# Clearing beside the ranking, searches first in each ranking turn, and keys by source scattered in a later stage

**Trace summary.** One profiled execution on the slowest core, in us unless ns is written; L12 is line 12 of the kernel. 1 busy time (PEld: TensorE's weight loads), 2 busy tenths in 40 slices (PEclk: granted clock), 3 DMA queues, 4 the chain that ended last, 5 costly groups with the idle time before them and its releaser, 6 DMA issues. The chain is left out here.

```text
span 4686.1 us, 64167 instructions
## 1 busy us (share of the span) xinstructions
PE 3598.1 (77%) x17336; PEld 2831.8 (60%) x17336; DVE 2788.7 (60%) x7595; ACT 1681.1 (36%) x3980; POOL 2001.1 (43%) x1837
## 2 busy tenths in 40 slices
PE   2565898878878399999599995999322537699985
PEld 1454566647766288888488884777211335578874
DVE  5446776657766377676466664888444435545553
ACT  0232643337768222221011112555343023345553
POOL 0562465547755255553233325776476634400000
PEclk5896999987779799999799997999655777899995
DMA  7103454446642322221111115665354756600019
GB/s 292 64 4 57 125 146 129 127 131 176 186 124 90 107 61 69 65 66 51 58 37 37 36 29 190 225 225 184 117 168 153 249 144 186 177 0 0 0 45 286
DMA packets 425784, 541.07 MB, mean 115 GB/s; under 512 B 72747, under 2 KB 367606, under 8 KB 425468
## 3 DMA queue, kind: packets, MB, share of 16 engines
q1 hardware_dynamic: 346077, 323.32, 21.4%
q0 software_dynamic: 79520, 215.56, 17.0%
HBM read 322.97 MB, written 215.73 MB: 115 GB/s over the span
## 5 line engine op out<-in xcount | busy, mean ns | idle before, releaser
L1679 DVE SCALAR_TENSOR_TENSOR l2e_M<-psum,coef,l2e_M 128x256 f32<-128x256 f32 x1332 | 581.1, 479 | 283.5 <-PE psum L1581 257.5
L1581 PE MATMUL psum<-l2e_Bhigh,l2e_gThigh 128*128 128x512 f32 x1480 | 581.0, 393 | 10.1 <-DVE l2e_M L1679 10.1
L1581 PE MATMUL psum<-l2e_Blow,l2e_gThigh 128*128 128x512 f32 x1480 | 577.7, 390 | 0.0
L1581 PE MATMUL psum<-l2e_Bhigh,l2e_gTlow 128*128 128x512 f32 x1480 | 577.1, 390 | 0.0
L1613 ACT ACTIVATE l2e_gThigh<-psum 128x512 fp32r<-128x512 f32 x74 | 44.2, 598 | 897.8 <-PE psum L1557 897.8
L1542 POOL TENSOR_TENSOR l2e_Mlow<-l2e_M,l2e_Mhigh 128x512 fp32r<-128x512 f32 x74 | 95.5, 1290 | 629.0 <-ACT l2e_Mhigh L1630 629.0
L1005 PE MATMUL psum<-l_W,l_aggT 128*128 128x256 f32 x1184 | 325.7, 398 | 0.0
L1581 PEld LDWEIGHTS psum<-l2e_Bhigh,l2e_gThigh 128*128 128x128 f32 x1480 | 278.8, 188 | 68.5 <-DVE l2e_M L1679 12.6
L1581 PEld LDWEIGHTS psum<-l2e_Bhigh,l2e_gTlow 128*128 128x128 f32 x1480 | 278.4, 188 | 58.5
L1581 PEld LDWEIGHTS psum<-l2e_Blow,l2e_gThigh 128*128 128x128 f32 x1480 | 278.6, 188 | 55.5
L872 POOL DMA_INDIRECT l_G<-sums,sorted_rec x222 | 239.8, 1080 | 142.7 <-PE psum L992 94.5
(11 more groups left out here) (440 smaller groups left out, 9289.4 us busy)
## 6 DMA issues: line engine op xcount, KB each, us to landing
sums<-R SPq DMA_DIRECT2D x148, 256.0 KB
node_sums<-zero SPq DMA_DIRECT2D x1, 18944.0 KB
dense_sums<-zero SPq DMA_DIRECT2D x1, 18944.0 KB
na_X<-in_x SPq DMA_DIRECT2D x37, 512.0 KB, 4.9
x<-na_X SPq DMA_DIRECT2D x37, 512.0 KB, 3.6
node_sums<-l2e_res SPq DMA_DIRECT2D x74, 256.0 KB, 2.2
nd_X<-x SPq DMA_DIRECT2D x37, 512.0 KB, 3.4
x<-nd_X SPq DMA_DIRECT2D x37, 512.0 KB, 3.3
```

Source lines behind the costliest of these rows:

```text
L1581: ins = nc.tensor.matmul(C.bank[1 + (i + 2 * par) % 4][:, :], gT[x][:, par, 2 * j + h, :], B[y][:, h, 2 * p:2 * p + 2, :].rearrange("p b d ...
L1679: ins = nc.vector.scalar_tensor_tensor(out=out, in0=bank, scalar=c, in1=out, op0=ALU.mult, op1=ALU.add)
```

**Old kernel.**

| what | value |
|---|---|
| median of three executions | 4695.76 us |
| the profiled execution's own time | 4687.59 us |
| its span | 4686.1 us, 64167 instructions |
| mean granted clock of TensorE, as a share of full speed | 0.858 |
| PE, DVE, ACT, POOL busy | 3598.1, 2788.7, 1681.1, 2001.1 us |
| PE L1581, three groups of matmuls of the two relational layers | 581.0, 577.7, 577.1 us |
| POOL L1542, idle before it, until ScalarE's `l2e_Mhigh` | 629.0 us |
| POOL L1514, DMA_INDIRECT x148 | 140.8 us, mean 951 ns |

**Task.**

```python
edge_index = jnp.stack([src, dst])
h = jnp.maximum(_layernorm(x), 0.0)     # L0: 4 convolutions over the edges, then a product
x = x + _L0_gnn_ref(h, edge_weight, ..., edge_index)
h = jnp.maximum(_layernorm(x), 0.0)     # L1: pruned weights, messages masked by their norm, locks
x = x + _L1_gnn_ref(h, edge_index, edge_weight, node_lock, W, b)
h = jnp.maximum(_layernorm(x), 0.0)     # L2: two relational layers, 10 bases, time decay
x = x + _L2_gnn_ref(h, basis1, ..., src, dst, edge_type_240)
h = jnp.maximum(_layernorm(x), 0.0)     # L3: sums by src and by dst, then two products
x = x + _L3_gnn_ref(h, edge_attr_256, edge_index, ...)

# every layer gathers rows by src and sums them by dst:
msg = h[src] * edge_weight[:, None]
agg = jax.ops.segment_sum(msg, dst, num_segments=N)
# only L3 also sums by src:
node_new = segment_sum(node2edge, src) + segment_sum(node2edge, dst)
```

**Patch.** The four clearing transfers move from the first block to the ranking block. In the ranking, VectorE takes `find` before `table` in each turn, and GpSimd scatters each record once, by destination. The scatter into `rec_s` is made in the second relational layer from the sorted records, two per step. Both columns of keys by source are loaded at the start of `nodes_l2`, and the tables made of them move from `sort_tables` to the start of `l3_edges`.

```diff
@@ index_nodes, first block, SyncE
-                sp.wait_ge(blank, 1)
-                sp.dma_start(sums[0:EP, 1:3, :]..., zero...).then_inc(filled, 16)
-                sp.dma_start(sums[ZROW:ZROW + 1, 1:3, :]..., zero[0:1, :]).then_inc(filled, 16)
-                sp.dma_start(dense[0:NP, :]..., zero...).then_inc(filled, 16)
-                sp.dma_start(rec_s[EP:EP + 1, :], zero[0:1, 0:REC].bitcast(I32)).then_inc(filled, 16)
@@ index_nodes, ranking block, SyncE
+                (the same five lines)
                 sp.wait_ge(filled, 64)
@@ ranking block, ScalarE, VectorE and GpSimd
-                    nc.scalar.activation(rank[:, s, :], value[:, r, 0:2], ACT.Copy)
+                    nc.scalar.activation(rank[:, s, :], value[:, r, 0:1], ACT.Copy)
-                walk(NC, [(3, table), (5, find)])
+                walk(NC, [(5, find), (3, table)])
-                    for k, table in enumerate((rec_d, rec_s)):
-                        nc.gpsimd.indirect_dma_start(out=table, out_offset=...(ap=rank[:, s, k:k + 1], axis=0), in_=recs[:, s, :], ...)
+                    nc.gpsimd.indirect_dma_start(out=rec_d, out_offset=...(ap=rank[:, s, :], axis=0), in_=recs[:, s, :], ...)
-                pool.wait_ge(put, 16 * 2 * NC)
+                pool.wait_ge(put, 16 * NC)
@@ sort_tables
-                sp.dma_start(skey[:, :], rec_s[0:EP, R_SRC].rearrange("(c p) -> p c", p=P), ...).then_inc(keyed, 16)
-                sp.dma_start(nkey[:, :], rec_s[1:EP + 1, R_SRC].rearrange("(c p) -> p c", p=P), ...).then_inc(keyed, 16)
...
-                (6 links on the keys by source, 4 matmuls, 9 links for their carry and edges)
@@ l2_edges, second layer, GpSimd
-                    walk(n, [(0, gather), (1, join), (4, low)], 4)
+                    def put_keys(s, r):
+                        for j in range(KC):
+                            nc.gpsimd.indirect_dma_start(out=rec_s, out_offset=edge_index(C, s * KC + j, R_RANKS),
+                                                         in_=C.rec[:, s * KC + j, :], in_offset=None).then_inc(keys_put, 16)
+                    walk(n, [(0, gather), (1, join), (4, low), (5, put_keys)], 4)
+                    pool.wait_ge(keys_put, 16 * KC * n)
@@ nodes_l2, SyncE, ahead of its loads
+                for keys, row in ((C.skey, 0), (C.nkey, 1)):
+                    sp.dma_start(keys[:, :], rec_s[row:EP + row, R_SRC].rearrange("(c p) -> p c", p=P), ...).then_inc(C.keyed, 16)
@@ l3_edges, VectorE, ahead of its steps
+                dve.wait_ge(C.keyed, 32)
+                (9 links that make src_keys and dense_row)
+                dve.wait_ge(ends, 1)
+                (9 links that make carry[1] and dense_fix)
@@ l3_edges, TensorE, ahead of its steps
+                pe.wait_ge(sorted_by_src, 3)
+                (4 matmuls that bring out the first and last keys of the chunks)
```

More of the change, by code:

```diff
@@ L201, in index_nodes @@
         recs = m.sb("recs", [P, NC, REC], I32)
-        rank = m.sb("rank", [P, NC, 2], U32)
+        rank = m.sb("rank", [P, NC, 1], U32)
         rld, numbered = m.sem("fields_loaded"), m.sem("edges_numbered")
@@ L309, in _ @@
             def _(sp):
+                sp.wait_ge(blank, 1)
+                sp.dma_start(sums[0:EP, 1:3, :].rearrange("(c p) k d -> p c (k d)", p=P),
+                             zero[:, :].rearrange("p (o x) -> p o x", o=1).broadcast_to([P, NC, 2 * D])).then_inc(filled, 16)
+                sp.dma_start(sums[ZROW:ZROW + 1, 1:3, :].rearrange("o k d -> o (k d)"), zero[0:1, :]).then_inc(filled, 16)
+                sp.dma_start(dense[0:NP, :].rearrange("(t p) d -> p t d", p=P),
+                             zero[:, 0:D].rearrange("p (o d) -> p o d", o=1).broadcast_to([P, NT, D])).then_inc(filled, 16)
+                sp.dma_start(rec_s[EP:EP + 1, :], zero[0:1, 0:REC].bitcast(I32)).then_inc(filled, 16)
                 sp.wait_ge(filled, 64)
@@ L402, in scatter @@
                     pool.wait_ge(packed, s + 1)
-                    for k, table in enumerate((rec_d, rec_s)):
-                        nc.gpsimd.indirect_dma_start(
-                            out=table, out_offset=bass.IndirectOffsetOnAxis(ap=rank[:, s, k:k + 1], axis=0),
-                            in_=recs[:, s, :], in_offset=None).then_inc(put, 16)
+                    nc.gpsimd.indirect_dma_start(out=rec_d, out_offset=bass.IndirectOffsetOnAxis(ap=rank[:, s, :], axis=0),
+                                                 in_=recs[:, s, :], in_offset=None).then_inc(put, 16)
                 walk(NC, [(0, scatter)])
-                pool.wait_ge(put, 16 * 2 * NC)
+                pool.wait_ge(put, 16 * NC)
 def rows(table, s, k):
@@ L472, in apply, with sort_tables @@
         return ins
-def sort_tables(nc, C, A, rec_d, rec_s, wK, wsum_d):
+def sort_tables(nc, C, A, rec_d, wK, wsum_d):
     with ExitStack() as ctx:
         m = Mem(nc, ctx)
-        keycol = m.sb("keycol", [P, 2, NC])
+        keycol = m.sb("keycol", [P, NC])
         shared = m.sb("shared", [P, NC])
         row0 = m.sb("row0", [P, P])
[L483 to L487, removed]
+        spare = m.sb("spare_row", [P, NC])
+        last_key = m.sb("last_key", [P, 1])
+        fix = m.sb("fix", [P, 1])
         decay = m.sb("decay", [P, NC]); dmax = m.sb("dmax", [P, 4]); now = m.sb("now", [P, 1])
@@ L494, in sort_tables @@
         wput, wback = m.sem("w_put"), m.sem("w_back")
-        loaded, keyed, cast, shown, made = (m.sem(x) for x in ("rec_loaded", "src_keys_loaded", "rec_cast", "keys_shown", "same_made"))
-        by_src = m.sem("src_steps")
+        loaded, cast, shown, made = (m.sem(x) for x in ("rec_loaded", "rec_cast", "keys_shown", "same_made"))
         ends, fixed, timed, expd = (m.sem(x) for x in ("chunk_ends", "fix_steps", "decay_steps", "decay_exp"))
@@ L503, in _ @@
                 sp.dma_start(now[:, :], A["now"].broadcast_to([P, 1])).then_inc(loaded, 16)
[L504 to L507, removed]
                 sp.wait_ge(wsteps, 11)
@@ L520, in _ @@
                 dve.wait_ge(loaded, 32)
-                nc.vector.tensor_copy(keycol[:, 0, :], C.rec[:, :, R_DST]).then_inc(cast, 1)
+                nc.vector.tensor_copy(keycol[:, :], C.rec[:, :, R_DST]).then_inc(cast, 1)
                 nc.vector.tensor_copy(C.weight[:, :], C.rec[:, :, R_W].bitcast(F32)).then_inc(cast, 1)
@@ L544, in _ @@
                 link0(nc.vector.memset(wsum[:, :], 0.0))
-                link0(nc.vector.memset(edge[:, 1:2], -1.0))
                 parts_of(nc, dve, link0, C.weight[:, :], wrest[:, :], [wparts[:, k, :] for k in range(3)])
@@ L570, in compare @@
                     dve.wait_ge(shown, s + 1)
-                    nc.vector.tensor_scalar(C.same_d[:, s * P:(s + 1) * P], C.bank[r][:, 0:P], keycol[:, 0, s:s + 1], None, ALU.is_equal, ALU.add,
+                    nc.vector.tensor_scalar(C.same_d[:, s * P:(s + 1) * P], C.bank[r][:, 0:P], keycol[:, s:s + 1], None, ALU.is_equal, ALU.add,
                                             accum_out=shared[:, s:s + 1]).then_inc(made, 1)
                 walk(NC, [(0, compare)], 4)
[L575 to L588, removed]
                 n = [0]
@@ L596, in _ @@
                 dve.wait_ge(ends, 1)
[L597 to L611, removed]
+                link2(nc.vector.tensor_copy(last_key[0:NC, :], C.bank[6][0:NC, 0:1]))
+                link2(nc.vector.scalar_tensor_tensor(out=C.carry[0][0:NC, :], in0=C.bank[5][0:NC, 0:NC], scalar=last_key[0:NC, 0:1],
+                                                     in1=C.upper[0:NC, 0:NC], op0=ALU.is_equal, op1=ALU.mult))
+                link2(nc.vector.tensor_scalar(fix[0:NC, :], C.part[0:NC, :], float(P), -1.0, ALU.mult, ALU.add))
+                link2(nc.vector.tensor_tensor(C.fix_row[0][0:NC, :], fix[0:NC, :], C.bank[6][0:NC, 1:2], ALU.add))
                 n = [0]
@@ L645, in show @@
                         pe.wait_ge(made, s - 3)
-                    nc.tensor.transpose(C.bank[r][:, 0:P], keycol[:, 0, s:s + 1].broadcast_to([P, P]), C.ident[:, :]).then_inc(shown, 1)
+                    nc.tensor.transpose(C.bank[r][:, 0:P], keycol[:, s:s + 1].broadcast_to([P, P]), C.ident[:, :]).then_inc(shown, 1)
                 def sum_weights(s, r):
@@ L654, in sum_weights @@
                         ins.then_inc(wsummed, 1)
-                pe.wait_ge(wparted, 8)
+                pe.wait_ge(wparted, 7)
                 walk(NC, [(0, show), (4, sum_weights)], 4)
                 pe.wait_ge(made, NC)
[L658 to L666, removed]
+                nc.tensor.matmul(C.bank[5][:, 0:NC], row0[:, :], keycol[:, :], start=True, stop=True)
+                nc.tensor.matmul(C.bank[6][0:NC, 0:1], keycol[:, :], C.ident[:, P - 1:P], start=True, stop=True)
+                nc.tensor.matmul(C.bank[6][0:NC, 1:2], shared[:, :], C.ident[:, 0:1], start=True, stop=True).then_inc(ends, 1)
                 pe.wait_ge(wsteps, 1)
@@ L671, in _ @@
                 pe.wait_ge(wsteps, 2)
-                pe.wait_ge(fixed, 4)
+                pe.wait_ge(fixed, 2)
```

(50 more changed lines are left out.)

**Predicted.** The prediction took the opening, one serial chain of counting, ranking and sorted tables, as where the change acts. Terms: 42 + 53 + 5 - 12 = 88 us less, so 4608 us, between 4588 and 4636.

**Effect.** Faster: a run takes 2.2% less time than it did.

The kernel after the change takes 4590.83 us (median of 4 executions, 4589.02 to 4596.73), against 4694.43 us before on the same chip (4 executions). The ratio is 0.9779, with a 95% interval of 0.9762 to 0.9796: 103.6 us less, where 88 were forecast. It lies in the range, near its lower end.

What follows compares the result with a forecast made beforehand.

Steps and rivals of the forecast that it cites:

- The clearing: Kernel's opening: the stage waits for SyncE's last clear at 130.2 us, TensorE idle 44.6 us; moving the clears saves 42 us.
- The turn: Ranking, 74 turns: searches put first run beside the present look-up; a turn falls from 2.78 to 2.05 us, saving 53 us.
- slack: Ranking: one scatter per turn in place of two leaves GpSimd slack; no gain of its own booked.
- The key loads: Start of the node stage: key loads ahead of its first load, one landing in 12.6 us, start it about 7 us later.
- Shorter links in the sorted tables: Sorted tables in the opening: fewer links, booked together with the shorter tail of scatters at about 5 us gained.
- the shorter tail of scatters: End of the ranking: fewer scatters trail, booked together with fewer links in the sorted tables at about 5 us gained.
- The wait for the last key scatters: Tail of the second relational layer: it waits for the last key scatters, a cost of about 3 us.
- The by-source links: Ahead of the last edge stage: links by source moved there cost about 2 us.
- The way to slower: Second relational layer: 148 new GpSimd scatters, 0.95 us each, delay messages; 141 us come back, about 4749 us; slower: chance 0.03.

**Why the prediction was right, and which terms were off.**

The main cause: the kernel became 103.6 us faster (4694.43 to 4590.83 us) because the opening lost about 115 us of waiting. The ranking began 41.6 us earlier, since SyncE's clears no longer held the block ahead of it open, and it took 73.3 us less (219.2 to 145.9), since neither VectorE's order nor GpSimd's second scatter held it any more. About 19 us were given back at the border of the second relational layer and the node stage.

**The clearing, forecast 42 us: right.** TensorE stood idle for 44.62 us until SyncE had issued the last clear. With the clears alone moved, the kernel took 4654.36 us, 40.7 us less than the kernel before run beside it (4695.09), and the ranking block lasted 219.2 us as without them. It was time held by the end of a block, not by the data. The prediction had the clearing end near 185 us, and SyncE had issued the last clear at 194.8; nothing waited for it.

**The turn, forecast 2.05 us and 53 us in all: the mechanism was right, the size was not.** The prediction said that searches put first would run beside the present look-up, and that TensorE's own work would then set the turn. That is what the trace shows: a turn at the end of the ranking that has no transposes left takes 1.66 us, and its look-up starts before the table addition beside it has ended. The mis-sized term is TensorE's work: it was read as 2.0 us, from the look-up's first load to the end of the last transpose, and rounded up. The trace after has 1.77 us from load to load, with TensorE busy throughout: the next look-up's first matmul starts 0.11 us after the pair of transposes starts, though that pair, as modelled, lasts 0.27 us. 0.28 us over 74 turns are about 20 us. The sum had a slip of 1 us besides: 74 times the forecast 0.73 us are 54 us, not 53. The Trainium skill says in Perfetto Trace Analysis, Identifying the Most-Contended Engine, that matmul busy time is a bad measure of how close a kernel is to roofline (the most that the engine can do), because matmuls are pipelined. The trace agrees: the matmuls of a turn before add up to about 1.98 us of busy time (21.32 us of the 30 from 200 to 230 us), and 1.77 us were enough for them.

**Two parts, each worth little alone.** The prediction booked the order as the gain and the scatter as slack that it leaves. Four kernels, all with the clears moved, show how they belong together (ranking block, from its first TensorE load to the read-back of the records):

| | two scatters per turn | one scatter per turn |
|---|---|---|
| addition first | 219.2 us | 218.9 us |
| searches first | 205.0 us | 145.9 us |

With the addition first, a turn lasts 2.78 us and GpSimd has time for two scatters of 1.27 us, so dropping one brings 0.3 us. With the searches first and two scatters, TensorE's turn is 1.78 us, but GpSimd needs 2.54 us per turn, falls behind, and the block ends when it has caught up: 14.2 us. Only both together bring 73.3 us. In whole kernels: with the addition put first again 4665.16 us, with the second scatter put back 4650.79 us, with both parts 4590.83 us. Moving the clears alone gave 4654.36 us. Against that, the dropped scatter alone cost 10.8 us and the new order alone brought 3.6 us, less than the spread of the runs; both kernels also load the keys ahead of the node stage.

**The key loads, forecast 7 us: right in kind, half in size.** They cost 14.3 us of lead at the first join of the node stage. The price was taken from one load that landed in 12.6 us; here the two of them landed in 19.2 and 22.0 us beside the gathers, and the first node load, queued behind them, held the join 14.71 us; whether the order of the queue or the full DMA engines held that load back stays open. With the two loads put behind the 21st node load, the first join came 9.8 us after the first gather and the kernel took 4578.06 us. The Trainium skill says in DMA: Bandwidth & Descriptors, Rules for kernel authors, that a strided last dimension lowers to one descriptor per element; the trace agrees: the two loads hold 18,944 keys of 4 bytes, and between 2733 and 2758 us 19,119 packets under 512 bytes were moved. The second load, 37.9 KB of keys, took 22.0 us to land where a node load of 512 KB takes a median of 3.6 us.

**The smaller terms.** Shorter links in the sorted tables: 3.2 us of lead, and the shorter tail of scatters is within the 73.3 us; 5 us were booked for both. The wait for the last key scatters in the second relational layer: 4.6 us (120.8 to 116.2), forecast 3. The by-source links at the head of the last edge stage: forecast 2 us, measured none, as they end at 3228.0 us and the first gathered rows come at 3231.3 us. The too-small gain of the turn (20 us) and the too-small price of the loads (7 us) partly cancelled, and the forecast gain came out 15.6 us too small (88 against 103.6). That the time lies in the range is in part luck: it is 2.8 us above the lower end of 4588, and with the loads of keys out of the way, at 4578.06 us, it lies below it.

**The way to slower that did not come.** The prediction priced 148 new scatters in the second relational layer at 141 us. There are 74, two in each of 37 steps: the count of the page is that of both layers. At 0.98 us they are about 72 us of GpSimd's time, and at most 0.7 us of it showed within the layer: from the first to the last transposes it took 515.2 us, against 514.5 before. GpSimd's idle time before its low parts, which ScalarE ends, fell from 629.0 to 536.7 us in place of it.

**What to carry to other kernels.**

Before a turn's order is changed, sum what each engine must do in a turn, start to start; the longest of these sums tells how much of the gain can be seen, and here it was GpSimd's 2.54 us with two scatters against TensorE's 1.77. A transfer that only has to be done later can be moved out of a block that does not need it, but a slow one should not stand ahead of the first load of a stage. Where two releasers end within a few hundredths of a microsecond, the arrow names one of them only, and the code must say which one the next instruction needs: here it named ScalarE's mask, and VectorE's search was the one that counted.

**What the runs showed of the hardware.**

Clearing at about 400 GB/s, with the DMA engines' share at 1.05, left the turn of the ranking as it was (219.2 us with and without it), and GpSimd's scatters were issued in 0.97 us with 0.30 us between them beside it. Only their landing grew: in the kernel after, the scatters issued between 145 and 185 us, beside the clearing, landed in a median of 6.5 us, and those issued from 204 us on, behind it, in 2.1 us. Nothing waits for a landing until the end of the block.

The loads of four-byte keys are slow by their packets, not by their bytes. In the kernel before, with little else beside them, the second landed in 12.6 us; between 365 and 379 us the trace has 20,318 packets, all under 512 bytes, and the DMA engines' share is 1.10 to 1.14 at 5 to 11 GB/s. Beside the gathers of the node stage the second load landed in 22.0 us.
